# Keys and values of the second cross attention projected inside the state loop, and that attention scheduled by head

**Trace summary.** The page is one execution under the profiler, slowest core; times in us unless marked ns, Lnnn a source line. Parts: engine busy times, 40 slices in busy tenths (PEclk is TensorE's granted clock), DMA queues, the critical chain, the costliest instruction groups (busy, mean ns, idle before and its releaser), DMA issues.

```text
span 2546.5 us, 27438 instructions
## 1 busy us (share of the span) xinstructions
PE 2126.5 (84%) x9809; PEld 1346.0 (53%) x9809; DVE 1558.0 (61%) x2116; ACT 794.3 (31%) x1212; POOL 90.0 (4%) x140
## 2 busy tenths in 40 slices
PE   5355558999997999999998898988787988978997
PEld 3112224566657877777774674555454555544443
DVE  3899997867664589999733643444444444036664
ACT  2221112211213478888621321222222222111221
POOL 0000000110000200000110000000000000000000
PEclk9576769999998999999999769999899995989998
DMA  5111131332230589999630102000000000200000
GB/s 187 52 39 39 51 108 38 105 119 84 86 141 3 208 339 356 366 351 363 261 114 0 36 1 84 1 19 18 19 18 19 1 1 1 102 34 3 6 8 10
DMA packets 66480, 241.37 MB, mean 95 GB/s; under 512 B 9416, under 2 KB 20412, under 8 KB 49884
## 3 DMA queue, kind: packets, MB, share of 16 engines
q1 hardware_dynamic: 58044, 216.31, 23.2%
q0 software_dynamic: 8352, 23.87, 2.9%
HBM read 215.99 MB, written 24.15 MB: 94 GB/s over the span
## 4 chain that ended last, share of the span: by engine, by line
PE 64%; DVE 16%; issue 13%; ACT 5%; DMA 1%; POOL 1%; DVEq 0%; SPq 0%; ACTq 0%; POOLq 0%
PE PS L1006 5%; PE PS L749 5%; PE PS L881 5%; PE PS L906 4%; PE PS L669 4%; PE PS L658 4%; PE PS L876 3%; PE PS L772 3%; PE PS L1023 3%; PE PS L753 2%; DVE ARENA L1474 2%; DVE ARENA L1484 2%; PE PS L803 2%; PE PS L978 2%; PE PS L925 2%
## 5 line engine op out<-in xcount | busy, mean ns | idle before, releaser
L1647 DVE TENSOR_TENSOR SPLIT<-REST,SPLIT 128x1024 fp32r<-128x1024 f32 x244 | 295.1, 1223 | 34.3 <-ACT SPLIT L1132 21.8
L612 PE MATMUL PS<-ARENA,ident 128*128 128x400 f32 x256 | 161.4, 774 | 162.6 <-DVE ARENA L1474 162.1
L1132 ACT ACTIVATE SPLIT<-REST 128x1024 fp32r<-128x1024 f32 x244 | 256.1, 1059 | 62.5 <-PE PS L776 39.0
L1254 ACT ACTIVATE SQ<-PS,ARENA 100x722 f32<-100x722 f32 x128 | 109.2, 858 | 347.1 <-DVE ARENA L1848 347.1
L612 PEld LDWEIGHTS PS<-ARENA,ident 128*128 128x128 f32 x256 | 62.6, 270 | 261.5 <-DVE ARENA L1474 228.3
L1848 DVE TENSOR_REDUCE ARENA<-PS 100x1 f32<-100x722 f32 x128 | 110.4, 904 | 137.3 <-PE PS L906 137.3
L876 PE MATMUL PS<-ARENA 128*128 128x361 f32 x384 | 147.0, 526 | 33.1 <-ACT ARENA L1247 16.2
L749 PE MATMUL PS<-SPLIT 128*128 128x512 f32 x640 | 172.4, 391 | 1.5 <-issue 1.5
L881 PE MATMUL PS<-ARENA 128*128 128x512 f32 (+1 forms) x288 | 134.7, 606 | 5.3 <-ACT ARENA L1237 4.0
L1006 PE MATMUL PS<-ARENA 128*128 128x512 f32 (+1 forms) x336 | 138.0, 572 | 0.7 <-ACT ARENA L1310 0.7
L1080 ACT ACTIVATE ARENA<-ARENA 128x800 f32<-128x800 f32 x64 | 61.5, 962 | 246.9 <-DVE ARENA L1470 236.0
(11 more groups left out here) (288 smaller groups left out, 3550.1 us busy)
## 6 DMA issues: line engine op xcount, KB each, us to landing
REST<-in_wcr SPq DMA_DIRECT2D x120, 1024.0 KB, 5.6
ARENA<-in_ctxT SPq DMA_DIRECT2D x16, 1083.0 KB, 7.7
ARENA<-bc_rows SPq DMA_DIRECT2D x32, 400.0 KB, 4.1
ARENA<-in_wf POOLq DMA_DIRECT2D x33, 256.0 KB, 3.2
quantised_weights<-ARENA POOLq DMA_DIRECT2D x33, 256.0 KB, 2.3
ARENA<-quantised_weights SPq DMA_DIRECT2D x3, 2816.0 KB, 15.4
ARENA<-in_ctxN SPq DMA_DIRECT2D x8, 960.0 KB
REST<-in_wcs SPq DMA_DIRECT2D x6, 1024.0 KB, 7.0
```

Of the source, the lines that this page charges most:

```text
L612: last = pe.matmul(PS[:, 2 * c + h, 0:HALF], ident[:, :], V[:, c % 2, h * HALF:(h + 1) * HALF], start=False, stop=False)
L1132: act.activation(CHW[c % 4].rearrange("p j o -> p (j o)"), CR[slot][:, c % 2 * CW:(c % 2 + 1) * CW], ACT.Copy).then_inc(ck_high, 1)
L1647: v.tensor_tensor(CLW[c % 4].rearrange("p j o -> p (j o)"), CR[slot][:, c % 2 * CW:(c % 2 + 1) * CW], CHW[c % 4].rearrange("p j o -> p (j ...
```

**Timings so far.**

| | before |
|---|---|
| median of 3 runs | 2547.78 us (2541.91 to 2550.44) |
| profiled execution, its own time | 2548.12 us |
| its span in the trace | 2546.5 us |
| TensorE matmul busy | 2126.5 us, 84% |
| VectorE busy | 1558.0 us, 61% |
| ScalarE busy | 794.3 us, 31% |
| mean granted TensorE clock | 0.899 |
| chain that ended last | TensorE 64%, VectorE 16%, issue 13%, ScalarE 5% |
| state loop | about 78 to 385 us |
| cross attention 1, from its first projection to its last product with the values | about 1548 to 2163 us |

**Reference program.**

```python
# layer 0, state recurrence: 512 channels x 16 states, 100 steps for each sequence
A_d = jnp.exp(A[None, None] * delta[..., None])
B_d = factor * Bm[:, :, None, :]          # factor = (A_d - 1) / A
h = Ad_t * h + Bd_t * x_t[..., None]
y = jnp.einsum('bdn,bn->bd', h, C_t)
...
# layer 1, cross attention with 16 heads of 32; y is the context, the same for both layers
q = (x @ Wq + bq).reshape(B, N, NUM_HEADS, HEAD_DIM)
k = (y @ Wk + bk).reshape(B, M, NUM_HEADS, HEAD_DIM)
v = (y @ Wv + bv).reshape(B, M, NUM_HEADS, HEAD_DIM)
attn = jax.nn.softmax(jnp.einsum('bnhd,bmhd->bhnm', q, k) * scale, axis=-1)
out = jnp.einsum('bhnm,bmhd->bnhd', attn, v).reshape(B, N, IMAGE_DIM)
h = jax.nn.relu(out @ W1 + b1)
return h @ W2 + b2
```

**Modification.**

- All keys and values of cross attention 1 (8 batches of 14 groups) are projected during the state loop into banks 4 to 7, read by ScalarE into four staging tiles, stored to DRAM, and loaded per batch later. Twelve groups run ahead of the loop.
- The state loop is written out in 64 rounds, channel block outermost, so that only four banks hold sums; it reloads the two rows of a state for every round (four buffers).
- Cross attention 1 is written out for all 8 batches. Scores, transposes and copies alternate by head; the third group of transposes has a bank of its own and is copied by ScalarE. The value bias is added after the normalisation, on ScalarE.
- The first two contexts for cross attention 0 are loaded again at the end of the state loop.

```diff
@@ TensorE, state loop
+            for g in range(AHEAD):                    # AHEAD = 12
+                kv_group(g)
             pe.wait_ge(proj_ev, 10)
-            for b in range(8):
-                pe.matmul(PS[:, b, 0:HALF], ident[:, :], ZERO, start=True, stop=False)
-            with pe.Fori(0, N // 2) as pair:
-                ...
+            for r in range(ROUNDS):                   # ROUNDS = 64
+                c, n = r // N, r % N
+                for g in groups_of(r, product_round):
+                    kv_group(g)
+                pe.wait_ge(v_ready, r + 1)
+                for h in range(2):
+                    last = pe.matmul(PS[:, 2 * (c % 2) + h, 0:HALF], ident[:, :], V[:, r % 2, h * HALF:(h + 1) * HALF],
+                                     start=(n == 0), stop=(n == N - 1))
+                last.then_inc(v_used, 1)
-            for b in range(8):
-                last = pe.matmul(PS[:, b, 0:HALF], ident[:, :], ZERO, start=False, stop=True)
@@ ScalarE, state loop
+            def kv_read(g):
+                b, i = g // NKV, g % NKV              # NKV = 14
+                act.wait_ge(kv_full, g + 1)
+                if g >= 4:
+                    act.wait_ge(s_kv[g % 4], 16 * (g // 4))
+                if i < 2 * KD:
+                    act.activation(STG[g % 4][:, 0:SH], PS[:, 4 + g % 4, 0:SH], ACT.Identity,
+                                   bias=col("bk", i // 2)).then_inc(kv_ev, 1)
+                else:
+                    rows = width(i - 2 * KD)
+                    act.activation(STG[g % 4][0:rows, :], PS[0:rows, 4 + g % 4, :], ACT.Copy).then_inc(kv_ev, 1)
+            for g in range(8):
+                kv_read(g)
+            for r in range(ROUNDS + 1):
+                if r < ROUNDS:
+                    c, n = r // N, r % N
+                    act.wait_ge(ad_free, r + 1)
+                    act.activation(AD[:, r % 2, :], DL[:, c, :], ACT.Exp, scale=AA[:, c, n:n + 1]).then_inc(ad_ready, 1)
+                for g in groups_of(r, read_round):
+                    kv_read(g)
@@ DMA, state loop
+            for r in range(4):
+                load_rows(r)
+            for g in range(8):
+                store_group(g)
+            for r in range(ROUNDS + 1):
+                if r + 4 < ROUNDS:
+                    sp.wait_ge(v_ready, r + 1)
+                    load_rows(r + 4)
+                for g in groups_of(r, read_round):
+                    store_group(g)
+                ...
@@ VectorE, end of the state loop: one block of channels at a time
-            v.wait_ge(y_ready, 1)
-            for h in range(2):
-                v.tensor_tensor(R[:, :, part], XT[:, :, part], PS[:, h:8:2, 0:HALF], ALU.add).then_inc(ln_in, 1)
+                    if i % N == 1 and i >= N:
+                        summed(i // N - 1)
+            summed(KD - 1)
@@ TensorE, cross attention 1
-            for g in range(NKV):
-                kv_group(0, 0, g, g % 8, first=True)
...
             def xattn_tensor(b, prev, nxt, e):
                 for p in range(NP):
+                    owner, last_pair, side = (prev, NP - 1, 1 - e) if p == 0 else (b, p - 1, e)
                     if b is not None:
-                        scores_pair(b, p, e)
+                        scores(b, 2 * p, e)
-                    groups = GROUPS[p] if nxt is not None else []
-                    if groups:
-                        kv_group(nxt, 1 - e, groups[0], 7)
+                    if owner is not None:
+                        transpose_group(owner, last_pair, 0)
+                    if b is not None:
+                        scores(b, 2 * p + 1, e)
                     if owner is not None:
-                        for i in range(3):
-                            if i == 2 and len(groups) > 1:
-                                kv_group(nxt, 1 - e, groups[1], 7)
-                            transpose_group(owner, last_pair, i)
+                        transpose_group(owner, last_pair, 1)
+                        ...
+                        transpose_group(owner, last_pair, 2)
                         if p % 2 == 0:
                             ...
                             values_quad(owner, last_pair // 2, side)
@@ ScalarE, cross attention 1
+            def probs_copied(b, p):
+                first = p % 2 * 12 + 8
+                act.wait_ge(ptx_full, b * (3 * NP) + (3 * p + 3))
+                act.activation(PTX[p // 2 % 2][:, first:first + 4, :], PS[:, 7, 0:4 * L].rearrange("p (j q) -> p j q", j=4),
+                               ACT.Copy).then_inc(ptx_act, 1)
@@ xbatches
-            turn(0, None, 1, 0)
-            with eng.Fori(0, B // 2 - 1) as two:
-                turn(two * 2 + 1, two * 2, two * 2 + 2, 1)
-                turn(two * 2 + 2, two * 2 + 1, two * 2 + 3, 0)
-            turn(B - 1, B - 2, None, 1)
+            for b in range(B):
+                turn(b, b - 1 if b else None, b + 1 if b + 1 < B else None, b % 2)
             turn(None, B - 1, None, 0)
```

More of the change, by code:

```diff
@@ L45 @@
 VEC = {}
-for _name, _n in (("delta_b", KD), ("dt_bias", KD), ("sel_b", KD), ("bo", KD), ("bq", KD), ("bk", KD),
+for _name, _n in (("delta_b", KD), ("dt_bias", KD), ("sel_b", KD), ("bo", KD), ("bq", KD), ("bk", KD), ("bv", KD),
                   ("b1", FM), ("b2", KD)):
@@ L154, in program @@
         SP1, SP2, SP3 = at(6400, KD, T), at(9600, KD, T), at(12800, KD, T)
-        BC = at(6400, 2, 2, T)
-        AD = at(9600, 2, T)
-        U, W, HS, V = at(11200, 2, T), at(12800, 2, T), at(14400, 2, T), at(16000, 2, T)
+        BC = [at(6400 + 2 * T * j, 2, T) for j in range(4)]
+        AD, U, W, HS = (at(12800 + 2 * T * j, 2, T) for j in range(4))
+        V = at(39232, 2, T)
         dw = at(17600, KD, D)
@@ L175, in program @@
         bc_dram = nc.dram_tensor("bc_rows", [2 * N, T], F32).ap()
+        xkw, xvw = at(33600, KC, D), at(33600 + KC * D, KC, D)
+        STG = [SQ[:, :, :].rearrange("p k t -> p (k t)")[:, D * j:D * (j + 1)] for j in range(4)]
+        kx_dram = nc.dram_tensor("keys", [B, P, KD * S], F32).ap()
+        vx_dram = nc.dram_tensor("values", [B, P, SJ * D], F32).ap()
         s_x, s_consts, s_wa, s_dw = sem("x_loaded"), sem("consts_loaded"), sem("gate_weights_loaded"), sem("delta_w_loaded")
-        s_rows_out, s_bc = sem("bc_rows_stored"), [sem(f"bc_loaded_{e}") for e in range(2)]
-        gate_pe, gate_act = sem("gate_product"), sem("gate_act")
+        s_rows_out, s_bc = sem("bc_rows_stored"), [sem(f"bc_loaded_{e}") for e in range(4)]
+        s_kv, kv_full, kv_ev = [sem(f"kv_stored_{j}") for j in range(4)], sem("kv_bank_full"), sem("kv_bank_read")
+        gate_pe, gate_act, setup = sem("gate_product"), sem("gate_act"), sem("setup_dve")
         dve = Count(sem("dve_done"))
-        xs_ready, gc_ready, newh_ready = sem("xs_ready"), sem("means_ready"), sem("new_h_ready")
         proj, proj_ev = sem("projected"), sem("projection_read")
         sp_dve, sp_act = sem("softplus_dve"), sem("softplus_act")
-        a_ready, inv_ready, tiny_sum = sem("a_ready"), sem("inv_ready"), sem("tiny_counted")
         ad_ready, ad_free = sem("decay_ready"), sem("decay_read")
@@ L192, in program, with product_round, read_round, groups_of @@
         s_out = sem("out_stored")
-        zero_ready, flag_read = sem("zero_ready"), sem("tiny_flag_read")
+        zero_ready = sem("zero_ready")
+        NKV, ROUNDS, AHEAD = 2 * KD + SJ, N * KD, 12
+        def product_round(g):
+            return (g - AHEAD) * ROUNDS // (B * NKV - AHEAD)
+        def read_round(g):
+            return (g - 8) // 2 if g < AHEAD else product_round(g) + 1
+        def groups_of(r, when):
+            return [g for g in range(8 if when is read_round else AHEAD, B * NKV) if when(g) == r]
         def sp_step(m):
@@ L353, in program @@
         HX = at(0, 2 * KD, T)
-        s_wx, s_wm, s_cx = sem("xattn1_weights_loaded"), sem("xattn1_mlp_loaded"), [sem(f"ctx1_loaded_{e}") for e in range(2)]
-        kv_full, k_read, v_read = sem("kv_bank_full"), sem("keys_read"), sem("values_read")
+        s_wx, s_wm, s_cx = sem("xattn1_weights_loaded"), sem("xattn1_mlp_loaded"), [sem(f"kv_loaded_{e}") for e in range(2)]
+        ptx_act = sem("xprobs_read_act")
         qx_read, qbx = sem("qx_read"), sem("qx_copied")
@@ L437, in _, with load_ctxT @@
             sp.dma_start(dw, dwT.rearrange("(k p) o -> p k o", p=P)).then_inc(s_dw, 16)
+            for dst, src in ((xkw, xk1), (xvw, xv1)):
+                sp.dma_start(dst, src.rearrange("(k p) o -> p k o", p=P)).then_inc(s_wx, 16)
+            def load_ctxT(b, e):
+                sp.dma_start(CT[e], ctxT[bass.ds(b, 1), :, :].rearrange("a (k p) s -> p (a k) s", p=P)).then_inc(s_ct[e], 16)
+            for e in range(2):
+                load_ctxT(e, e)
             for dst, src in ((wq0, wq0T.rearrange("(k p) o -> p k o", p=P)), (wk0w, wk0.rearrange("(k p) o -> p k o", p=P)),
@@ L463, in _, with load_rows, store_group @@
             sp.wait_ge(sp_dve, 3 * KD + 2)
[L464 to L474, removed]
```

(214 more changed lines are left out.)

151 lines of the change are left out of this document (53 added, 98 removed).

**After the run.** The edit cost 3.9% of the run time.

The change made the kernel slower: 2644.54 us (median of 4 runs, 2643.13 to 2649.35) against 2545.29 us (4 runs), a ratio of 1.0391 with a 95% interval of 1.0367 to 1.0416. The profiled execution has a span of 2642.3 us and a mean granted TensorE clock of 0.837, against 0.899.

The account below looks back on a forecast made before the run. VectorE paced the state loop before, TensorE the second cross attention; afterwards TensorE's 330 us would exceed VectorE's 307 in the loop. From 2545.29 us, some 145 saved and about 40 added gave 2440 us, range 2385 to 2490.

Parts of the forecast that it names:

- some 145 us saved in the second cross attention: Second cross attention: projections leaving, three loop turns and a finer pipeline together save some 145 us.
- some 40 us lost in the state loop: State loop takes on key and value projections and sums, with store waits and some savings: net about +40 us.
- 98 us for seven batches' projections: Second cross attention: seven batches no longer project the next batch's keys and values, 14 us each, 98 us saved.
- 33 us for the first batch's: Ahead of the second cross attention's loop: the first batch's projection leaves, about 33 of 56 us saved.
- the loop turns that it names without a price: Second cross attention: three loop turns and a little from the finer pipeline also leave; no separate size given.
- the gain from the new order by head: Second cross attention: odd-pair scores no longer wait for both exponentials; 0.7 us in 14.7, about 20 us in all.
- the 14 us for a batch: Second cross attention: a batch with next-batch projections takes about 73 us, the last without about 59, so 14 saved.
- as forecast (12): Start of the state loop: ScalarE waits for stores queued behind four row loads, about 12 us.
- was to grow by 33 us, from 307 to 340: State loop: TensorE work of 330 us exceeds VectorE's 307, and value rounds exceed 4.8 us, so about 340 us.
- the forecast gave 8: State loop: the closing zero matmuls and most of the residual sum go, saving about 8 us.
- the limit that the forecast had put at 330 us: State loop: TensorE's key and value groups, 240 us, plus 64 sums of four matmuls, 90 us, make 330 us.
- The strongest way to the other side: State loop: if TensorE's clock stays 0.68, 330 us become 485 and the kernel takes about 2,590 us; slower 0.03.

**Why the prediction was wrong.**

The forecast was 2440 us, 2385 to 2490; the kernel took 2644.54. It had two terms: some 145 us saved in the second cross attention, some 40 us lost in the state loop. In the profiled executions, stage by stage, the first came out as 27 us lost and the second, with the cross attention behind the loop, as 68 us lost. The 145 us is also less than its own parts: 98 us for seven batches' projections, 33 us for the first batch's and 20 us for a finer pipeline make 151 us, before the loop turns that it names without a price.

**The step that failed is the gain from the new order by head.** The forecast counted scores, transposes and copies alternating by head as a slightly finer pipeline, worth 0.7 us in the 14.7 that two pairs of heads took in the last batch before. The changed kernel took 3.9 us more there, 18.6 against 14.7. The main cause of the measured outcome is this order: with the scores of a pair's two heads issued side by side again, and the rest of the change kept, the kernel took 2514.39 us, 130 us less than the changed kernel and 1.2% faster than before. Scores of two heads lie on different groups of 32 rows of TensorE's array; issued in turn, two heads take 2.73 us at the lower clock, the time of one. Issued head by head, with transposes between, each takes 2.72 us. Of the 5.4 us that this adds to two pairs, 3.8 came back with the side-by-side scores (14.8 us for two pairs); TensorE then stands idle more, busy 100.8 of 122 us where it was busy 146.2 of 155. The row was in view: the last batch before, without projections, took 59 us with its heads side by side, and the forecast carried those 59 us over to an order in which they are not. The Trainium skill says under "TensorEngine Tiling (Array Packing)", Key Properties, that tiles of the array operate independently and can execute weight loads and matmuls in parallel; the trace agrees, with 2.73 us for two heads against 2.72 for one.

**The projections had a use that the sum did not price: the clock.** In the batches before, which also projected, the granted clock was between 0.88 and 1.00, so mostly at the level of 2.4 GHz; in the last batch, without, it was 0.50, the level of 1.2 GHz. After the change all batches ran at 0.50 to 0.52, although TensorE was busy 146 of 155 us there with scores, transposes and value products. The forecast had the row with 0.50 and said nothing of it; it worried about the clock of the state loop instead, where it rose from 0.68 to 0.96. That row's 59 us already held the low clock, so the 14 us for a batch are not wrong by it; what the sum missed is that a batch without projections could cost much less at the upper level. With the scores side by side and three added 128x128 products per pair, whose results are overwritten, the clock was 0.95, a batch took 51.5 us instead of 61, and the kernel took 2426.97 us instead of 2514.39. That 2426.97 us lies inside the forecast range does not support the forecast, since that kernel has another order and added products.

The time from the normalisation ahead of the stage to its MLP, read in the chain or the timeline of each run:

| scores | added products per pair | clock in the batches | stage, us |
|---|---|---|---|
| before the change: side by side, with projections | none | 0.88 to 1.00 | 636.9 |
| the change: by head | none | 0.50 | 663.9 |
| by head | three | 0.77 | 622.2 |
| by head | six | 0.94 | 677.0 |
| side by side | none | 0.50 | 534.5 |
| side by side | three | 0.95 | 454.1 |

The order is worth 129 us without added products and 168 us with three; the three products, their own time included, are worth 42 and 80 us. The forecast for the stage was 637 - 145 = 492 us. Of the 172 us it missed by, 129 are the order. The other 42 are what remains between 492 and 534.5: the forecast made a batch of 59 - 20/8 = 56.5 us, and with the old order a batch takes 61 us, 36 us more in eight batches; the last few us were not traced. Two pairs take 14.8 us there, not the 14.0 of the forecast: with the old order, the other new parts of the schedule, the extra transposing bank and the copy on ScalarE, brought none of the 20 us either. Why a batch takes 2 us more than the 59 of the last batch before was not tested; that one had no next batch's scores behind its last pairs.

**The state loop: what set its pace was missed, and the loss came out too small.** From the start of VectorE's first output product to that of its last it took 297.6 us before (86.1 to 383.7). The same in the changed kernel, and in the changed kernel with each round's stores of keys and values issued ahead of its wait and its row load:

```profile
L1537 DVE SCALAR_TENSOR_TENSOR ARENA<-ARENA x64: 1043/1046/1051, 98.7 to 453.9; 128x800 f32<-128x800 f32 x64
```

```profile
L1537 DVE SCALAR_TENSOR_TENSOR ARENA<-ARENA x64: 1042/1047/1052, 98.0 to 414.4; 128x800 f32<-128x800 f32 x64
```

That is 355.2 and 316.4 us. The start came 12.6 us later, as forecast (12). The loop itself was to grow by 33 us, from 307 to 340, because TensorE's products would set it, and grew by 57.6. Behind the loop, up to the normalisation that follows cross attention 0, some 2 us came back where the forecast gave 8. TensorE was not what set it: four staging tiles, and stores issued only behind the wait for that round's output and behind an 800 KB row load, held ScalarE, which held the decay, which held VectorE. With the stores issued first the loop took 316.4 us and the kernel 2598.0 us, 46.5 less. What is left is about what TensorE's products need, the limit that the forecast had put at 330 us: 56 x 1.9 (key groups, 3.8 us for two) + 44 x 2.58 (value groups, 5.15 us for two) + 64 x 1.5 (sums) = 316 us. TensorE is busy 306 of 320 us there, VectorE 294, and ScalarE still waits some 11 us for stores, so TensorE is the nearest limit and not shown to be the only one. The forecast saw stores behind loads at the start only.

**The strongest way to the other side was the wrong one.** It had the clock fail in the state loop, for 2590 us. The clock rose there, to 0.96, and fell to 0.50 where the projections had left.

What was not run: a kernel with both the side-by-side scores and the stores ahead of the row loads, so whether the two gains add up is open; and the by-head schedule with its extra bank taken out, so what that bank alone is worth is open too.

**What to carry to other kernels.**

Before reordering small products, look at which of them the trace shows running together: an order that looks finer can take apart products that shared the array. When work is moved out of a stage, read the granted clock of a stretch that already lacks it, and take durations for the new kernel from there, and only for an order that stays the same. When a producer is throttled by staging tiles, issue the stores that free them ahead of loads that have rounds to spare.

**What the runs showed of the hardware.**

A busy TensorE ran at its lower level here: over two batches of the changed kernel it was busy 146.2 of 155 us at a granted clock of 0.50, with score products of 32 rows, transposes and products into 32 columns. With 128x128 products added the clock rose: three per pair gave 0.77 and six 0.94 with the scores by head, three gave 0.95 with the scores side by side. Three added products per pair, of no use to the result, made the kernel faster in both orders: 2601.76 against 2644.54 us, and 2426.97 against 2514.39 us.
